# Attention with value matmuls of two steps in one run, and a new order of score tiles on TensorE

**Trace summary.** How to read it: one execution, slowest core, us unless ns; L and a number is a source line. 1 busy time by engine, 2 the same in 40 slices (tenths; PEclk the granted TensorE clock), 3 DMA queues, 4 the chain that set the end, 5 groups by cost and what they waited for, 6 DMA issues and landing times.

```text
span 1798.1 us, 26200 instructions
## 1 busy us (share of the span) xinstructions
PE 1629.1 (91%) x7190; PEld 883.0 (49%) x7190; DVE 1120.0 (62%) x2681; ACT 1035.2 (58%) x2099; POOL 434.3 (24%) x632
## 2 busy tenths in 40 slices
PE   5759857799999999999999999999999869999994
PEld 3324313355555555555555655555555434344441
DVE  5452853467767767767767767766766455555544
ACT  3334552466666666666666666666666545654444
POOL 2000000233433433433443433443443200000000
PEclk8979988699999999999999999999999989999997
DMA  2000000000000000000000000000000100000000
GB/s 80 0 0 0 1 5 19 3 7 12 17 6 10 16 6 10 14 7 10 12 10 10 6 16 10 6 16 10 6 16 8 46 1 1 0 0 0 1 0 23
DMA packets 53954, 18.99 MB, mean 11 GB/s; under 512 B 43308, under 2 KB 52889, under 8 KB 53913
## 3 DMA queue, kind: packets, MB, share of 16 engines
q1 hardware_dynamic: 53912, 18.49, 3.9%
HBM read 9.04 MB, written 1.05 MB: 6 GB/s over the span
## 4 chain that ended last, share of the span: by engine, by line
PE 83%; ACT 7%; DVE 6%; issue 1%; SPq 1%; DMA 0%; POOL 0%; DVEq 0%; ACTq 0%; POOLq 0%
PE bank L1148 17%; PE bank L1135 15%; PE scores_ps L1109 10%; PE scores_ps L1110 7%; PE bank L1098 7%; PE scores_ps L1239 4%; PE bank L1156 4%; PE bank L1215 3%; PE bank L1239 3%; PE scores_ps L1092 2%; PE scores_ps L971 1%; ACT ot L520 1%; SPq L303 1%; PE scores_ps L1023 1%; PE scores_ps L1051 1%
## 5 line engine op out<-in xcount | busy, mean ns | idle before, releaser
L400 POOL TENSOR_SCALAR AR<-AR,rowinv 128x640 f32<-128x640 f32 (+7 forms) x512 | 381.6, 749 | 684.7 <-DVE rowinv L813 672.3
L808 DVE CUSTOM_DVE_ANT_0 AR<-scores_ps,AR 128x640 f32<-128x640 f32 (+7 forms) x512 | 382.3, 751 | 174.7 <-PE scores_ps L1110 150.7
L506 ACT ACTIVATE AR<-AR,negmax 128x640 f32<-128x640 f32 (+7 forms) x512 | 390.9, 768 | 6.8 <-DVE negmax L808 6.6
L1135 PEld LDWEIGHTS bank<-consts,AR 128*128 128x128 f32 x2304 | 266.1, 141 | 166.1 <-issue 97.7
L1148 PE MATMUL bank<-AR,v_head 128*64 128x512 f32 (+3 forms) x1536 | 332.2, 511 | 0.0
L1135 PE MATMUL bank<-consts,AR 128*128 128x128 f32 x2304 | 319.9, 275 | 1.5 <-ACT AR L530 1.5
L530 ACT ACTIVATE AR<-bank 128x512 f32<-128x512 f32 (+3 forms) x384 | 187.9, 489 | 222.6 <-PE bank L1135 218.4
L838 DVE COPY AR<-bank 128x512 f32<-128x512 f32 (+3 forms) x384 | 212.0, 552 | 82.9 <-PE bank L1135 76.2
L1109 PE MATMUL scores_ps<-k_hi,qA 128*128 128x512 f32 (+3 forms) x384 | 157.6, 410 | 3.4 <-DVE negmax L808 1.9
L1109 PEld LDWEIGHTS scores_ps<-k_hi,qA 128*128 128x128 f32 x384 | 72.3, 188 | 174.8 <-issue 104.1
L1109 PE MATMUL scores_ps<-k_hi,qB 128*128 128x512 f32 (+3 forms) x384 | 136.9, 357 | 0.0
(11 more groups left out here) (272 smaller groups left out, 2063.8 us busy)
## 6 DMA issues: line engine op xcount, KB each, us to landing
v_head<-AR SPq DMA_DIRECT2D x32, 256.0 KB, 2.9
wq<-in_L_attn_W_qkv SPq DMA_DIRECT2D x16, 64.0 KB, 1.8
wk<-in_L_attn_W_qkv SPq DMA_DIRECT2D x32, 32.0 KB, 1.8
wo<-in_L_attn_W_out SPq DMA_DIRECT2D x16, 64.0 KB, 1.8
out<-AR SPq DMA_DIRECT2D x4, 256.0 KB, 2.8
AR<-in_L_wmod SPq DMA_DIRECT2D x2, 384.0 KB
AR<-in_L_ffn_expert_w SPq DMA_DIRECT2D x1, 768.0 KB
AR<-in_L_ffn_expert_w SPq DMA_DIRECT2D x1, 512.0 KB
```

The source lines that it names most:

```text
L400: g.tensor_scalar(probs[c][j][h], probs[c][j][h], rowinv[:, 8 * c + i:8 * c + i + 1], 1.0, ALU.mult, ALU.mult).then_inc(sem("probs_ready"), 1)
L506: A(probs[c][j][h], biased[i % 2][:, 0:width[c][j]], ACT.Exp, scale=-1.0, bias=negmax[:, 8 * c + i:8 * c + i + 1], accum_out=rowsum[:, 8 * ...
L808: V.tensor_tensor_reduce(out=biased[i % 2][:, 0:n], in0=sp_[:, 0:n], in1=bias_tab[h][:, S - n:S], scale=-HEAD ** -0.5, scalar=3e38, op0=AL ...
L1135: t = nc.tensor.transpose(bank[4 + h][:, j * P:(j + 1) * P], probs[c][j][h][:, s * P:(s + 1) * P], ident)
```

**Old kernel.**

| what | value |
|---|---|
| median of 3 runs | 1803.16 us (1800.76 to 1808.9) |
| span of the profiled execution | 1798.1 us, 26200 instructions |
| mean granted TensorE clock over the span | 0.955 |
| TensorE busy | 1629.1 us, 91% of the span |
| VectorE, ScalarE, GpSimd busy | 1120.0 (62%), 1035.2 (58%), 434.3 us (24%) |
| share of TensorE in the chain that ended last | 83% |
| two starts of the output projection, half a key/value head apart | 870.20 and 904.30 us |
| ScalarE: copy of a transposed bank (L530), exponential (L506), its sum read (L506) | 489, 768 and 192 ns on the mean |
| VectorE: copy of a transposed bank (L838), bias pass of a tile (L808) | 552 and 751 ns on the mean |

**Task.**

```python
B, S, _ = inputs.shape
qkv = inputs @ W_qkv
q = qkv[..., :Q_DIM].reshape(B, S, NUM_Q_HEADS, HEAD_DIM).transpose(0, 2, 1, 3)
...
k = jnp.repeat(k, NUM_QUERIES, axis=1)
v = jnp.repeat(v, NUM_QUERIES, axis=1)
...
bias = ALIBI_SLOPES[:, None, None] * rel[None, :, :]
scores = jnp.einsum('bhqd,bhkd->bhqk', q, k) / math.sqrt(HEAD_DIM)
scores = scores + bias[None]
...
scores = jnp.where(causal[None, None], scores, -jnp.inf)
attn = jax.nn.softmax(scores, axis=-1)
out = jnp.einsum('bhqk,bhkd->bhqd', attn, v)
out = out.transpose(0, 2, 1, 3).reshape(B, S, Q_DIM)
return out @ W_out
```

**Patch.** The value matmuls of steps s - 2 and s - 1 are run together in even steps (values_pair), behind the score tiles of the step; odd steps have none. For that pt gets a third buffer, and the counts that wait for av_done move by one. The tables TILE_PLAN and PROJ_PLAN say which score tiles and projections stand in which step; the tiles of the first stretch are 14 where they were 15. The output projection moves from step 0 to step 1, the copy of bank 6 behind the exponentials of step 0, the addition to the sum of heads to step 2. VectorE takes the reciprocals of a step's tiles in one instruction, one step later. GpSimd builds the next head's bias tables ahead of the last tile of the head's last group. A line of "..." leaves lines out.

```diff
...
     biased = [take(S) for _ in range(2)]
-    pt = [[take(CH) for _ in range(2)] for h in range(2)]
+    pt = [[take(CH) for _ in range(3)] for h in range(2)]
     bias_tab = [take(S) for h in range(2)]
...
-    FIRST_TILES = 15
-    PROJ_STEP = 3
+    FIRST_TILES = 14
+    TILE_PLAN = {1: [(1, (0, 1)), (1, (2, 3)), (1, (4, 5)), (1, (6, 7)), (2, (0,)), (2, (1, 2)), (2, (3,)), (2, (4, 5))],
+                 0: [(1, (6,)), (1, (7,)), (1, ()), (1, ())]}
+    PROJ_PLAN = {0: {3: 0}, 1: {4: 1, 5: 2, 6: 3}}
+    def proj_at(k, s, last):
+        n = PROJ_PLAN[k % 2].get(s)
+        return None if last or n is None else 4 * (k // 2) + n
     def tiles_at(gg, k, s, last):
-        if k % 2:
-            ahead, ii = (1, (2 * s, 2 * s + 1)) if s < 4 else (2, (2 * s - 8, 2 * s - 7) if s < 7 else (6,))
-        else:
-            ahead, ii = 1, (7,) if s == 0 else ()
+        ahead, ii = TILE_PLAN[k % 2][s]
         if last and k + ahead > 3:
...
-                sp.wait_ge(sem("av_done"), 2 + STEPS * g + 12 * (b + 1))
+                sp.wait_ge(sem("av_done"), 3 + STEPS * g + 12 * (b + 1))
                 sp.dma_start(v_head[b][:, :, :], v_all[:, 8 * b:8 * b + 8, bass.ds(g * HEAD + HEAD, HEAD)]).then_inc(sem(f"v_loaded{b}"), 16)
...
-        def scale_group(gg, k):
-            c = k % 2
-            for j in range(4):
-                for h in range(2):
-                    i = 2 * j + h
-                    pool.wait_ge(sem("rowinv_ready"), TILES * gg + 8 * k + i + 1)
-                    apart()
-                    g.tensor_scalar(probs[c][j][h], probs[c][j][h], rowinv[:, 8 * c + i:8 * c + i + 1], 1.0, ALU.mult, ALU.mult).then_inc(sem("probs_ready"), 1)
+        def scale_tile(gg, k, i):
+            c, j, h = k % 2, i // 2, i % 2
+            pool.wait_ge(sem("rowinv_ready"), TILES * gg + 8 * k + i + 1)
+            apart()
+            g.tensor_scalar(probs[c][j][h], probs[c][j][h], rowinv[:, 8 * c + i:8 * c + i + 1], 1.0, ALU.mult, ALU.mult).then_inc(sem("probs_ready"), 1)
...
         bias_tables(0)
-        scale_group(0, 0)
+        for i in range(8):
+            scale_tile(0, 0, i)
...
             for k in range(4):
-                if k == 3 and not last:
-                    pool.wait_ge(sem("biased_ready"), TILES * gg + TILES)
-                    bias_tables(gg + 1)
-                if k < 3:
-                    scale_group(gg, k + 1)
-                elif not last:
-                    scale_group(gg + 1, 0)
+                ng, nk = (gg, k + 1) if k < 3 else (gg + 1, 0)
+                if k == 3 and last:
+                    continue
+                for i in range(8):
+                    if k == 2 and i == 7 and not last:
+                        pool.wait_ge(sem("biased_ready"), TILES * gg + TILES)
+                        bias_tables(gg + 1)
+                    scale_tile(ng, nk, i)
...
                     act.wait_ge(sem("av_done"), E_ + 1)
-                    A(pt[0][s % 2][:, lo:CH], bank[4][:, lo:CH], ACT.Copy).then_inc(sem("ptA_copied"), 1)
-                    if s == 0 and not (first and k == 0):
-                        act.wait_ge(sem("av_done"), 2 + E_)
-                        out_copy(4 * gg + k - 1)
+                    A(pt[0][(step0[k] + s) % 3][:, lo:CH], bank[4][:, lo:CH], ACT.Copy).then_inc(sem("ptA_copied"), 1)
                     for ng, nk, i, _ in tiles_before(gg, k, s, first, last):
                         exp_tile(ng, nk, i)
-                    if k % 2 and PROJ_STEP <= s < PROJ_STEP + 4 and not last:
-                        proj_hi(gg + 1, 2 * (k - 1) + s - PROJ_STEP, k // 2)
+                    if s == 0 and not (first and k == 0):
+                        act.wait_ge(sem("av_done"), 3 + E_)
+                        out_copy(4 * gg + k - 1)
+                    n = proj_at(k, s, last)
+                    if n is not None:
+                        proj_hi(gg + 1, n, k // 2)
         heads(act, body)
-        act.wait_ge(sem("av_done"), 2 + STEPS * KV_HEADS)
+        act.wait_ge(sem("av_done"), 3 + STEPS * KV_HEADS)
         out_copy(4 * KV_HEADS - 1)
...
-        def row_inverse(T, c, i):
+        def row_inverse(T, c, i, m=1):
             dve.wait_ge(sem("probs_exp"), T + 1)
-            V.reciprocal(rowinv[:, 8 * c + i:8 * c + i + 1], rowsum[:, 8 * c + i:8 * c + i + 1]).then_inc(sem("rowinv_ready"), 1)
+            cols = slice(8 * c + i - m + 1, 8 * c + i + 1)
+            V.reciprocal(rowinv[:, cols], rowsum[:, cols]).then_inc(sem("rowinv_ready"), m)
...
                 row_inverse(T - 2, (T - 2) // 8, (T - 2) % 8)
+        row_inverse(FIRST_TILES - 1, 1, 5, 2)
...
                     dve.wait_ge(sem("av_done"), E_ + 1)
-                    V.tensor_copy(pt[1][s % 2][:, lo:CH], bank[5][:, lo:CH]).then_inc(sem("ptB_copied"), 1)
-                    for ng, nk, i, T in tiles_at(gg, k, s, last):
-                        bias_tile(ng, nk, i, T)
-                        if i >= 2:
-                            row_inverse(T - 2, nk % 2, i - 2)
-                    before = tiles_before(gg, k, s, first, last)
-                    if before and before[-1][2] == 7:
-                        _, nk, _, T = before[-1]
-                        row_inverse(T - 1, nk % 2, 6)
-                        row_inverse(T, nk % 2, 7)
-                    if s == 0 and not (first and k == 0):
+                    V.tensor_copy(pt[1][(step0[k] + s) % 3][:, lo:CH], bank[5][:, lo:CH]).then_inc(sem("ptB_copied"), 1)
+                    if s == 2 and not (first and k == 0):
                         if k == 1:
...
                         add_head(4 * gg + k - 1, (k - 1) % 4)
-                    if k % 2 and PROJ_STEP <= s < PROJ_STEP + 4 and not last:
-                        proj_lo(gg + 1, 2 * (k - 1) + s - PROJ_STEP, k // 2)
+                    for ng, nk, i, T in tiles_at(gg, k, s, last):
+                        bias_tile(ng, nk, i, T)
+                    before = tiles_before(gg, k, s, first, last)
+                    if before:
+                        _, nk, i, T = before[-1]
+                        row_inverse(T, nk % 2, i, len(before))
+                    n = proj_at(k, s, last)
+                    if n is not None:
+                        proj_lo(gg + 1, n, k // 2)
...
-        pe.sem_inc(sem("av_done"), 2)
+        pe.sem_inc(sem("av_done"), 3)
         pe.sem_inc(sem("wout_done"), 1)
...
                 pe.wait_ge(sem("ptB_copied" if h else "ptA_copied"), 1 + E_ + 1)
-                t = MM(bank[6][h * HEAD:(h + 1) * HEAD, lo:CH], v_head[b][:, s, :], pt[h][s % 2][:, lo:CH], start=(s == 0), stop=(s == steps[k] - 1))
+                t = MM(bank[6][h * HEAD:(h + 1) * HEAD, lo:CH], v_head[b][:, s, :], pt[h][(step0[k] + s) % 3][:, lo:CH], start=(s == 0), stop=(s == steps[k] - 1))
             t.then_inc(sem("av_done"), 1)
...
+        def values_pair(gg, k, s):
+            E_ = STEPS * gg + step0[k] + s
+            if s:
+                values(E_ - 2, k, s - 2, 4 * gg + k, 16 * gg + 16)
+                values(E_ - 1, k, s - 1, 4 * gg + k, 16 * gg + 16)
+            else:
+                values(E_ - 2, (k - 1) % 4, steps[k - 1] - 2, 4 * gg + k - 1, 0)
+                values(E_ - 1, (k - 1) % 4, steps[k - 1] - 1, 4 * gg + k - 1, 0)
         def body(gg, first, last):
...
                 for s in range(steps[k]):
-                    E_ = STEPS * gg + step0[k] + s
                     turn(gg, k, s)
-                    if s:
-                        values(E_ - 1, k, s - 1, 4 * gg + k, 16 * gg + 16)
-                    elif not (first and k == 0):
-                        values(E_ - 1, (k - 1) % 4, steps[k - 1] - 1, 4 * gg + k - 1, 0)
                     tiles = tiles_at(gg, k, s, last)
...
                         scores(ng, nk, i, T)
-                    if s == 0 and not (first and k == 0):
+                    if s % 2 == 0 and not (first and k == 0 and s == 0):
+                        values_pair(gg, k, s)
+                    if s == 1 and not (first and k == 0):
                         if k == 1:
                             pe.wait_ge(sem("wo_loaded"), 16 * gg + 16)
-                        project_out(4 * gg + k - 1, 8 * gg + (8 if last or k < 2 else 12))
-                    if k % 2 and PROJ_STEP <= s < PROJ_STEP + 4 and not last:
-                        n = 2 * (k - 1) + s - PROJ_STEP
-                        if s == PROJ_STEP and k == 1:
+                        project_out(4 * gg + k - 1, 8 * gg + 8 + (0 if last else (0, 1, 4, 5)[k]))
+                    n = proj_at(k, s, last)
+                    if n is not None:
+                        if n == 0:
                             pe.wait_ge(sem("wqk_loaded"), 48 * gg + 96)
...
         heads(pe, body)
+        values(STEPS * KV_HEADS - 2, 3, 6, 4 * KV_HEADS - 1, 0)
         values(STEPS * KV_HEADS - 1, 3, 7, 4 * KV_HEADS - 1, 0)
...
```

**Forecast.** TensorE's own stream was taken to bound the attention loop. A gain of 0.75 us per half, 24 us over 32 halves, less 4 us and 3 us, gave net 17 us: 1786 us, range 1766 to 1808.

**Outcome.** The edit cost 2.8% of the run time.

The changed kernel takes 1855.26 us (median of 4 runs, 1849.16 to 1856.39) against 1802.85 us before: ratio 1.0285, 95% interval 1.0259 to 1.0312. It is slower, by 52 us.

A forecast was written before the change was run, and what follows sets the result against it.

The forecast's parts named there:

- Small new waits of 0.1 us a half, 3 us: In each half KV head of the attention loop: small new waits would cost 0.1 us, 3 us in all.
- The price of the order, 0.5 us per half head: TensorE's stream: 39 runs of one kind per half head become 34, at 0.10 us per change of kind.
- a wait of the output projection: Output projection, one step later: its 0.18 us wait for the value sums' copy vanishes, with restart 0.2 to 0.3 us.
- The strongest way to a slower kernel: Odd to next even step: score buffer reuse needs 2.2 us of copy, exponential and bias; 38 us lost, 1817 us.
- the 7 us set against the gain: Costs against the gain: 4 us for the last head's back-to-back transposes and 3 us for small new waits.
- The 4 us for the last head: Last head, few score tiles: transposes of neighbouring steps stand back to back, the second waits for copies; estimated 4 us.

**Why the prediction was wrong.**

The forecast was 1786 us, a gain of 17 us; measured were 1855.26 us, a loss of 52 us. The main cause: the change also put work of other kinds into new places, and there TensorE has to wait for it. The new waits make 80.6 us and the lower clock behind some of them 20.4 us; the order itself is 3.33 us a head shorter, 50 us over 15 of the 16 key/value heads, so 51 us are lost, an estimate beside the 52 us measured. With the bias tables put back behind a scaling, a load of weights put earlier and three projections moved two steps apart, the changed kernel took 1746.06 us, a ratio of 0.9685 to the kernel before.

**The step that failed: "Small new waits of 0.1 us a half, 3 us".** The prediction set the waits that the change would bring to TensorE at 3 us in all, with no row behind it. The trace after has 91.4 us in four waits of TensorE (30.8, 29.6, 19.9 and 11.1 us), of which the kernel before had 10.8 us. They are:

- The scaling of a group's last tile waits on GpSimd behind two bias tables that were put ahead of it, 2.58 us; TensorE waits up to 1.94 us for it, and behind the wait, in 12 of 15 heads, the granted clock falls to half for some 3.4 us, 1.7 us more. With the tables behind the scaling and nothing else changed, the kernel took 1816.71 us.
- The first projection of the next head came from the fourth step of a long group to the last step of the short group before it. Its weights are loaded behind the output projection of the head before, which itself moved a step later, and TensorE waits up to 1.72 us for them. With only that load put earlier it took 1815.44 us; this edit also cut the falls of the clock from 12 to 5.
- The three projections of a long group write one bank, and ScalarE and VectorE still read the first out of it when the second wants to write, 0.66 us long. Projections stood in neighbouring steps before as well, but an odd step has no value matmuls now and is over sooner. With the three in every other step and nothing else changed, it took 1799.8 us. Each long group was then 1.53 us shorter, 46 us in all, and only 0.66 us of the 1.53 us is the wait; much of the rest is better neighbours in TensorE's own order.
- VectorE's part of that early projection delays the copy of the next transposes by 0.78 us. This is read from the timeline alone: the wait stays in the kernel with the three edits above, 22.7 us in all, and no run took it away.

The prediction read TensorE's 895 of 900 us busy, and VectorE's 71%, as proof that only TensorE's own stream counts. That is true of the order as it was. A full engine shows that all others deliver in time, and not by how much: no row gave the slack of a single semaphore, and three of the four waits can be read in the diff from what was moved (the tables, the projections, the weights behind the output projection). The Trainium skill (Perfetto Trace Analysis, Optimization Strategy) says to find the gaps on the engine one works on and which semaphore each waits for. The traces here agree: three of the four waits above led to the three edits that took 109 us off the changed kernel.

**The price of the order, 0.5 us per half head, was too small.** It was one price of 0.10 us for any change of kind, five of them a half; with 0.25 us for a wait of the output projection the forecast came to 0.75 us a half. Without its new waits and the lower clock a head of the changed kernel takes 64.87 us where it took 68.20 us, 1.67 us less a half. Two steps of transposes and values went from 3.96 us to 3.50 or 3.67 us, by what the transposes stand behind, so 0.29 to 0.46 us per pair and about six pairs a half: an estimate of 1.7 to 2.8 us. In the kernel with all three edits half a head takes 32.25 us where it took 34.10 us, 1.85 us less although a wait of 0.78 us is in it. Eight transposes take 0.97 us ahead of values and 0.79 us behind a projection and ahead of scores; a projection takes 0.96 us behind values and 0.86 us behind scores: which neighbour it is sets the price, not their number.

**What held.** The output projection's wait for the copy of the value sums went from 6.5 us to 0.7 us in all, as forecast. The strongest way to a slower kernel that the prediction named, score tiles waiting for the bias pass of two tiles before, did not come: 1.5 us in the whole trace. The loss came by another way, and the 1817 us given for that way left out the 7 us set against the gain; with them it would have been 1824 us. The 4 us for the last head, where steps have few score tiles, look too many by the trace: TensorE waits there four times for ScalarE's copy, 0.25 to 0.35 us each, 1.2 us in all; no run of its own tried it.

**What to carry to other kernels.**

When the engine that bounds a kernel is full, list everything in a diff that other engines deliver to it, and for each the time from its start to the first use, in the new order; a shorter stream uses up slack that no busy share shows. Take a change apart into its order and the moves around it before judging either: here the order, with three projections moved two steps apart, was worth 57 us, and the moves around it hid that under a loss of 52 us. Price neighbours in a TensorE stream by pairs from the timeline, not by a mean for every change of kind.

**What the hardware showed beside.**

- Behind an idle time of 1.94 us in an otherwise full TensorE stream the granted clock fell from 2.4 to 1.2 GHz (0.51 of full speed in a stretch of 2 us that lay in it) in 12 of 15 heads. There the wait cost 1.94 + 1.7 us, and with that wait taken away the clock did not fall once in the loop, although waits of up to 1.7 us for weights were still in it. The length of the wait alone does not decide it: with the weights loaded earlier the clock fell behind only 5 of 15 such waits, with the projections further apart behind 8.
- The same eight transposes of 128x128 float32 took 0.79 us between a projection and scores, 0.84 us between values and scores, and 0.96 us between scores and scores. What in the engine makes the difference no run separates.
